# Three projections moved ahead of a stage boundary, filler matmuls with zeros, and a rotation written in two GpSimd instructions

**Trace summary.** The page is one execution under the profiler, slowest core; times in us unless marked ns, Lnnn a source line. Parts: engine busy times, 40 slices in busy tenths (PEclk is TensorE's granted clock), DMA queues, the critical chain, the costliest instruction groups (busy, mean ns, idle before and its releaser), DMA issues. The chain is left out here.

```text
span 1666.6 us, 23640 instructions
## 1 busy us (share of the span) xinstructions
PE 1531.9 (92%) x7335; PEld 1111.4 (67%) x7370; DVE 1063.0 (64%) x2782; ACT 772.2 (46%) x1900; POOL 781.7 (47%) x903
## 2 busy tenths in 40 slices
PE   7989789999999999999997889889899998999998
PEld 6888567787777777547464556556656667855646
DVE  4798567777787776633344777767767865743331
ACT  3556467777777777310122434434444444411110
POOL 4997346656566555201024657647746752210101
PEclk9999999999999999999999999999999999989999
DMA  8534852322332231510022000000000024000000
GB/s 301 185 159 178 331 227 102 127 105 73 133 123 100 102 127 45 229 57 1 1 90 64 1 1 1 1 1 1 1 1 1 1 106 149 1 1 1 13 1 13
DMA packets 38204, 131.35 MB, mean 79 GB/s; under 512 B 6240, under 2 KB 22880, under 8 KB 25664
## 3 DMA queue, kind: packets, MB, share of 16 engines
q1 hardware_dynamic: 38080, 129.85, 20.9%
HBM read 107.81 MB, written 22.02 MB: 78 GB/s over the span
## 5 line engine op out<-in xcount | busy, mean ns | idle before, releaser
L1907 PE MATMUL ps<-big,x_and_work 128*128 128x512 f32 x384 | 191.0, 622 | 0.0
L128 POOL TENSOR_TENSOR x_and_work<-x_and_work 128x512 f32<-128x512 f32 (+1 forms) x22 | 23.9, 1086 | 304.6 <-DVE x_and_work L120 304.0
L912 ACT ACTIVATE x_and_work<-ps 128x512 f32<-128x512 f32 (+1 forms) x68 | 40.6, 597 | 236.2 <-PE ps L802 236.2
L1711 POOL TENSOR_TENSOR x_and_work<-x_and_work 128x512 f32<-128x512 bf16 x64 | 74.2, 1159 | 142.2 <-DVE x_and_work L1754 142.2
L2407 POOL TENSOR_TENSOR big<-big,consts 128x4 f32<-128x4 f32 x64 | 65.7, 1027 | 150.4 <-DVE big L2219 146.5
L1028 DVE TENSOR_TENSOR x_and_work<-ps,x_and_work 128x512 f32<-128x512 f32 (+1 forms) x66 | 45.6, 691 | 139.4 <-PE ps L808 138.6
L1932 PE MATMUL ps<-consts,x_and_work 128*128 128x128 f32 x528 | 86.3, 286 | 50.5 <-POOL x_and_work L1889 26.3
L802 PE MATMUL ps<-x_and_work,side 128*128 128x512 f32 (+1 forms) x272 | 130.2, 601 | 0.0
L808 PE MATMUL ps<-x_and_work,side 128*128 128x512 f32 (+1 forms) x272 | 128.9, 596 | 0.0
L837 PE MATMUL ps<-big,x_and_work 128*128 128x256 f32 (+1 forms) x544 | 125.4, 384 | 0.0
L1326 PE MATMUL ps<-ring,xq 128*128 128x512 f32 x384 | 115.9, 432 | 5.2 <-ACT x_and_work L1468 5.2
(11 more groups left out here) (347 smaller groups left out, 4087.6 us busy)
## 6 DMA issues: line engine op xcount, KB each, us to landing
ring<-blocks SPq DMA_DIRECT2D x48, 1024.0 KB, 4.8
blocks<-ring SPq DMA_DIRECT2D x20, 1024.0 KB, 3.9
wproj<-blocks SPq DMA_DIRECT2D x8, 1024.0 KB, 19.2
side<-in_f_wg SPq DMA_DIRECT2D x2, 2112.0 KB, 11.2
side<-in_f_wu SPq DMA_DIRECT2D x2, 2112.0 KB, 14.7
big<-in_b_wproj SPq DMA_DIRECT2D x1, 4096.0 KB, 29.0
big<-in_f_wd SPq DMA_DIRECT2D x2, 2048.0 KB, 16.5
big<-in_b_wq SPq DMA_DIRECT2D x1, 2048.0 KB, 13.2
```

Source lines behind the costliest of these rows:

```text
L1711: nc.gpsimd.tensor_tensor(sp[:, pair % 2, :], ybf[:, pair % 2, :], mbf[:, pair % 2, :], ALU.add)
L1907: last = nc.tensor.matmul(ps[:, PJ_BANK[u % 2], :], xT[b % 2][:, c, t * P:(t + 1) * P], wt[:, c, cols], start=c == 0, stop=c == HC - 1)
```

**Starting point.**

| what | value |
|---|---|
| median of 3 runs | 1668.01 us |
| the profiled execution's own time | 1668.67 us |
| its span | 1666.6 us |
| PE busy, whole span | 1531.9 us (92%) |
| GpSimd (POOL) busy, whole span | 781.7 us (47%) |
| granted clock, 190.0 to 197.5 us | 1.00 |
| granted clock, 197.5 to 204.3 us | 0.69, PE busy 0.17 us |
| granted clock, 204.3 to 214.0 us | 0.68, PE busy 7.66 us |
| granted clock, 214.0 to 220.0 us | 0.73, PE busy 5.08 us |
| granted clock, 220.0 to 225.0 us | 1.00, PE busy 4.57 us |
| second self attention, 930 to 1330 us | PE busy 360.3 of 400 us, POOL busy 252.9 of 400 us |

**Computes.**

```python
# end of the first sublayer
x = _layernorm(x + _L0_attn_ref(x, ...))
# first cross attention, per batch of 256 rows: 16 heads of 128, 8 groups
ln_out = _ln(hidden_states, ln_w, ln_b)
q = _ln(_fp8_linear_pertensor(ln_out, wq, wq_scale, q_in_scale).reshape(b, s, g, hpg, d), qln_w, qln_b)
k = _ln(_fp8_linear_pertensor(ln_out, wk, wk_scale, k_in_scale).reshape(b, s, g, d), kln_w, kln_b)
# ... v, qx from ln_out and kx, vx from cond likewise; two softmax attentions; output projection
# second self attention: rotary embedding of the first 64 of 128 columns of every q and k head
def apply_rope(x, pos):
    x1, x2, rest = (x[..., :half], x[..., half:ROPE_DIM], x[..., ROPE_DIM:])     # half = 32
    return jnp.concatenate([x1 * cos - x2 * sin, x1 * sin + x2 * cos, rest], axis=-1)
```

**Modification.** Units k0, k1 and q0 of the first batch are projected at the end of `attn0` into banks 4, 5 and 7, and the first two are squared and summed there; matmuls with zeros into bank 0 are put into the tail's waits and around the units. `xattn0` starts with these units in their banks, begins q1 and kx as the next ones, and moves the work on the v and qx inputs and a memset into its slots. In `attn1` the rotation's three multiplications become one over the doubled rows, and the addition reads the second product with its halves swapped; the tables are laid out to fit.

```diff
     high_ready, high_sent, low_ready, *sent = g.sems("a_high a_high_copied a_low a_sent0 a_sent1 a_sent2")
-    var_in, rstd_in_ready, z_ready, zt_ps, ln_ready, yin_ready, step_ready = g.sems(
-        "a_var_in a_rstd_in a_z a_zt_ps a_ln a_yin a_step")
+    var_in, rstd_in_ready, z_ready, zt_ps, ln_ready, yin_ready, step_ready, xq_ready = g.sems(
+        "a_var_in a_rstd_in a_z a_zt_ps a_ln a_yin a_step a_xq")
     xT = w.f32(HC, S)
...
     z, lnT, yin, xq, step_in, s_in = g.b_in
+    UNITS, UNIT_BANK = [("k", 0), ("k", 1), ("q", 0)], (4, 5, 7)
+    unit_sq, unit_ss = g.b_units
+    unit_ps, unit_squared, unit_meansq = g.b_unit_sems
     SPLIT = [("proj", m) for m in range(4)] + [("q", m) for m in range(4)] + [("qx", m) for m in range(4)]
...
     parts = g.ring[:, :].rearrange("p (s h n) -> p s h n", s=RING, h=2)
+    blocks = g.ring[:, :].rearrange("p (s h k n) -> p s h k n", s=RING, h=2, k=HC)
     def whole(kind, m):
...
                 last.then_inc(zt_ps, 1)
+            def unit(i):
+                kind, t = UNITS[i]
+                j = EARLY.index(kind)
+                if t == 0:
+                    pe.wait_ge(xq_ready, j + 1)
+                    pe.wait_ge(g.block_loaded[j], 16)
+                if i == 1:
+                    pe.wait_ge(y_taken, B)
+                for k in range(HC):
+                    for part in range(2):
+                        last = nc.tensor.matmul(ps[:, UNIT_BANK[i], :],
+                                                xq[:, EARLY_AT[j], k * S + t * P:k * S + (t + 1) * P],
+                                                blocks[:, j, part, k, :],
+                                                start=k == part == 0, stop=k == HC - 1 and part == 1)
+                last.then_inc(unit_ps, 1)
+            def zeros(count):
+                for _ in range(count):
+                    nc.tensor.matmul(ps[:, 0, :], g.zerosb, g.mask_sparse, start=True, stop=True)
             def beside(b, s):
...
                 behind(n // NH, n % NH)
+                zeros({66: 3, 68: 4, 70: 3}.get(n, 0))
+            unit(0)
+            unit(1)
+            zeros(4)
+            unit(2)
+            zeros(10)
         @block.scalar
...
                     copy_high(SPLIT_SLOT.index(n - 1))
+            for i in range(2):
+                act.wait_ge(unit_ps, i + 1)
+                nc.scalar.activation(unit_sq[:, i], ps[:, UNIT_BANK[i], :], ACT.Square).then_inc(unit_squared, 1)
         @block.vector
...
                     input_step(n - STEP_IN)
+            for i in range(2):
+                dve.wait_ge(unit_squared, i + 1)
+                after(nc.vector.tensor_reduce(unit_ss[:, i], unit_sq[:, i].rearrange("p (h d) -> p h d", h=4),
+                                              AX_X, ALU.add))
+                nc.vector.scalar_tensor_tensor(out=unit_ss[:, i], in0=unit_ss[:, i], scalar=1.0 / P,
+                                               in1=g.eps[:, 0:4], op0=ALU.mult,
+                                               op1=ALU.add).then_inc(unit_meansq, 1)
         @block.gpsimd
...
                 nc.gpsimd.drain()
-                nc.gpsimd.tensor_tensor(xq[:, j], s_in[:, i], step_in[:, i], ALU.subtract)
+                nc.gpsimd.tensor_tensor(xq[:, j], s_in[:, i], step_in[:, i], ALU.subtract).then_inc(xq_ready, 1)
             norm(3)
...
     block_loaded = g.block_loaded
-    pj_ps, ring_out, sq_ready, ms_ready, rr_ready, qn_ready, tq_ps = g.sems(
-        "b_pj b_ring_out b_sq b_ms b_rr b_qn b_tq")
+    IN_FRONT, SQUARED = 3, 2
+    pj_ps, sq_ready, ms_ready = g.b_unit_sems
+    ring_out, rr_ready, qn_ready, tq_ps = g.sems("b_ring_out b_rr b_qn b_tq")
     sc_ps, sm_ready, p_ready, pt_ps, pt_ready, o_ps = g.sems("b_sc b_sm b_p b_pt_ps b_pt b_o")
...
     qn = w.f32(2, HG * P)
-    sq = w.f32(2, HG * P)
+    w.at += 2 * HG * P
+    sq, ss = g.b_units
     pr = w.f32(2, 512)
...
     rs = w.f32(2, 8)
-    ss = w.f32(2, HG)
+    w.at += 2 * HG
     rr = w.f32(2, HG)
...
-    units = [(0, "kx", 0, 0, -5), (0, "k", 0, 0, -5), (0, "k", 0, 1, -4), (0, "q", 0, 0, -3), (0, "q", 0, 1, -3),
+    units = [(0, "k", 0, 0, -5), (0, "k", 0, 1, -5), (0, "q", 0, 0, -4), (0, "q", 0, 1, -3), (0, "kx", 0, 0, -3),
              (0, "vx", 0, 0, -2), (0, "v", 0, 0, -1), (0, "v", 0, 1, -1)]
...
         if slot < 0:
-            return [(0, "qx")] if slot == FIRST else []
+            return [(0, kind) for at, kind in ((-5, "v"), (-3, "qx")) if slot == at]
         b, n = slot // NTASK + 1, slot % NTASK
         return [(b, kind) for kind in SOURCES if STEP[kind] == n and b < B]
-    inputs = [(0, "v")] + [e for slot in range(FIRST, NSLOT) for e in inputs_at(slot)]
+    inputs = [e for slot in range(FIRST, NSLOT) for e in inputs_at(slot)]
     def rounded(b, kind):
...
             for n in begun(slot):
-                project(n)
+                if n >= IN_FRONT:
+                    project(n)
             if 0 <= slot - 2 < NSLOT:
...
             for n in begun(slot):
-                if n in norm_of:
+                if n in norm_of and n >= SQUARED:
                     squares(n)
...
             norm_stats(nc, g, after, r, st, mv, NT, var_ready)
-        nc.vector.memset(vx, 0.0).then_inc(cleared, 1)
-        input_step(*inputs[0])
         for slot in range(FIRST, NSLOT + 3):
...
             for u in begun(slot):
-                if u in norm_of:
+                if u in norm_of and u >= SQUARED:
                     unit(u)
+            if slot == -3:
+                nc.vector.memset(vx, 0.0).then_inc(cleared, 1)
             if slot in (NSLOT + 1, NSLOT + 2):
...
             norm_end(nc, g, r, mv, rstd, rows_of(g, b, NT), NT).then_inc(rows_normed, 1)
-        round_in(*inputs[0])
         for slot in range(FIRST, NSLOT + 3):
...
     def rotate(eng, rows, tables, room, heads):
-        a, c = (room[:, i, 0:heads * 64].rearrange("p (h d) -> p h d", h=heads) for i in range(2))
-        def table(lo, hi):
-            return tables[:, lo:hi].unsqueeze(1).to_broadcast([P, heads, hi - lo])
-        eng.tensor_tensor(a, rows[:, :, 0:64], table(0, 64), ALU.mult)
-        eng.tensor_tensor(c[:, :, 0:32], rows[:, :, 32:64], table(64, 96), ALU.mult)
-        eng.tensor_tensor(c[:, :, 32:64], rows[:, :, 0:32], table(96, 128), ALU.mult)
+        both = room[:, :, 0:heads * 64].rearrange("p i (h d) -> p i h d", h=heads)
+        eng.tensor_tensor(both, rows[:, :, 0:64].unsqueeze(1).to_broadcast([P, 2, heads, 64]),
+                          tables.rearrange("p (i d) -> p i d", i=2).unsqueeze(2).to_broadcast([P, 2, heads, 64]),
+                          ALU.mult)
         eng.drain()
-        return eng.tensor_tensor(rows[:, :, 0:64], a, c, ALU.add)
+        a, c = (both[:, i].rearrange("p h (k d) -> p h k d", k=2) for i in range(2))
+        return eng.tensor_tensor(rows[:, :, 0:64].rearrange("p h (k d) -> p h k d", k=2), a, c[:, :, ::-1, :],
+                                 ALU.add)
     def rotate_unit(eng, u):
...
                   Carve(g.room, HC * S).f32(2, HC * S))
+        g.b_units = (Carve(g.work, 7168).f32(2, 512), Carve(g.work, 12832).f32(2, 4))
+        g.b_unit_sems = g.sems("b_pj b_sq b_ms")
         g.block_loaded = g.sems("b_block0 b_block1 b_block2")
...
     cos, sin = np.cos(ang), np.sin(ang)
-    z["rope"] = np.concatenate([cos, cos, -sin, sin], 1).astype(np.float32).reshape(3, P, P).transpose(1, 0, 2)
+    z["rope"] = np.concatenate([cos, cos, sin, -sin], 1).astype(np.float32).reshape(3, P, P).transpose(1, 0, 2)
     gains = []
...
         a = i["L1_attn_" + n]
-        gains.append(np.concatenate([a[:64], a[32:64], a[:32]]))
+        gains.append(np.concatenate([a[:64], a[:64]]))
     z["d_gains"] = np.stack(gains)
```

**Forecast.** The prediction took a chain of latencies through all engines to bound the cross attention's start, and TensorE's waits for the rotation the second place. 1668 - 6.5 - 4.5 = 1657 us, range 1649 to 1665.

**Effect.** Run time stayed within half a per cent, down by 0.39%.

| what | before | changed |
|---|---|---|
| median, first comparison, 14 runs each | 1666.76 us | 1659.68 us |
| lowest to highest | 1662.62 to 1672.27 | 1654.26 to 1666.15 |
| ratio, 95% interval | | 0.9961 (0.9947 to 0.9974) |
| span of the profiled execution | 1666.6 us | 1658.5 us |
| first cross attention: block's start to first scores | 204.36 to 224.34: 20.0 us | 204.56 to 224.11: 19.6 us |

The changed kernel took 7.1 us less. Timed once more further down, the same code took 0.1 us less than the kernel before (1663.35 against 1663.49 us), so the table of stages matters more here than the total.

The account below looks back on a forecast made before the run.

Parts of the forecast that it names:

- forecast 4.5 us less in TensorE's waits: Second self attention: the shorter rotation saves half of about 9 us, since other waits end soon after.
- estimated at 1.28 us: GpSimd's rotation in the second self attention: one instruction of 512 columns at 1.28 us, 0.37 us less in 64 rotations.
- 25 waits times 0.37 us: Second self attention: about 25 TensorE waits for the rotation, each 0.37 us shorter, give 9 us; half counted, 4.5 us.
- The other waits: Second self attention: waits ending soon after the rotation's take over, so only half of 9 us is gained.
- forecast 7 us less with three projections moved ahead of the boundary: Start of cross attention: k0, k1 and q0 run in an existing wait, so the chain to first scores loses 7 us.
- q1 and kx still have to be projected, normed and turned, some 12 to 13 us: Start of cross attention: the chain left before the first scores, in place of 20 us from 204.4 to 224.3.
- the zeros' help to the clock: Around the cross attention's boundary: taken as small, since PE waits again right behind the zeros.
- The last ten zeros: End of the first self attention: may hold the block open about 1 us longer, against the 7 us less.
- the 6.5 that it took: Start of cross attention: net gain of 6.5 us, after 7 us less and about 1 us for the last zeros.
- the class within 0.5%: Whole kernel: time changes by no more than 0.5%, chance 0.31.
- the one that it held likeliest: Whole kernel: faster by over 0.5%, chance 0.64.

**Why the prediction was half right.**

All numbers of stages come from nine traces: one of the kernel before, two of the changed kernel, two with the rotation alone, and one each of the units alone, the memset later, zeros at the new block's start, and the units without zeros.

| kernel | start of cross attention | second self attention, of it low clock | stages behind, of it low clock |
|---|---|---|---|
| before | 20.0 us | 552.2, 17.1 | 265.6, 6.8 |
| units alone (old rotation) | 19.6 | 552.1, 17.1 | 260.6, 1.8 |
| rotation alone | 20.0 | 546.5, 15.4 | 270.4, 11.9 |
| rotation alone, again | 18.9 | 544.4, 13.7 | 262.3, 3.4 |
| changed | 19.6 | 546.0, 15.3 | 264.0, 5.1 |
| changed, again | 17.0 | 546.6, 15.3 | 264.0, 5.2 |
| changed, memset later | 15.1 | 545.6, 15.3 | 270.4, 11.9 |
| changed, zeros at the block's start | 15.8 | 545.8, 13.6 | 263.9, 5.1 |
| changed, without zeros | 17.3 | 546.5, 15.4 | 270.4, 11.9 |

The start runs from the opening of the cross attention's block to its first scores. "Of it low clock" is an estimate of the time lost there: over windows of 5 us, the missing share of the granted clock times the window, summed, without the last 15 us of the execution, where TensorE has little or nothing left to do.

The main cause of the measured 7.1 us is the rotation in the second self attention: the traces show it by stage, and no repeated total confirms it. The first pair of traces, kernel before and changed kernel, is 8.1 us apart. Of these 6.2 us lie in the second self attention and 1.6 us in the stages behind, whose code the change does not touch; 0.4 us lie at the start of the cross attention, and they are taken back by a block that opens 0.4 us later, counted from the last projection of the first self attention (9.13 us against 8.69). The middle, from the first scores of the cross attention to the second self attention, took 624.5 and 624.4 us.

- **The rotation, forecast 4.5 us less in TensorE's waits: borne out, with the clock on top.** The wide multiplication was estimated at 1.28 us and took 1.27, and the stage is 5.5 to 7.8 us shorter in all seven traces with the new rotation than in the two with the old. Less the time at low clock it took 535.0 and 535.1 us with the old rotation and 530.3 to 532.2 with the new: 2.8 to 4.8 us less by this estimate, about the half of 25 waits times 0.37 us that was counted. The rest, 1.7 to 3.5 us, is clock, which the forecast left out: 17.1 us were lost to it in both traces with the old rotation and 13.6 to 15.4 in those with the new. That the rotation itself brought this is not shown. The other waits do step in, as forecast: TensorE's wait for VectorE's scaled probabilities rose from 10.6 to 20.1 us while that for the rotation fell from 26.3 to 18.7. The two sides of this do not sum to the gain, so how the 0.37 us passes through the ring of waits is not settled by these rows.
- **The start of the cross attention, forecast 7 us less with three projections moved ahead of the boundary: wrong.** Against the 20.0 us of the trace before, it gave 0.4 us in the first trace and 3.0 in the second, and the old start itself took 18.9 us in one of its three traces. The step that failed is "q1 and kx still have to be projected, normed and turned, some 12 to 13 us". It took 17 to 19.6 us. Two costs were left out. The memset of 1.76 us was moved from a moment when VectorE waited into the chain; with the memset one slot later the start took 15.1 us, against 17.0 at the same clock, so it cost 1.9 us. And the clock stayed low behind the boundary: the granted clock was 0.65 at 204.3 to 214 us in the first trace and 0.82 in the second, and 2.6 us lie between their starts. The forecast took the zeros' help to the clock as small and named no cost of a low clock in its 12 to 13 us. With 20 more zeros inside the new block the granted clock was 1.00 throughout and the start took 15.8 us with the memset still in the way; less the 1.9 us of the memset that is 13.9, an estimate, since no run has both. So about 1 us more than the forecast chain stays unexplained.
- **The last ten zeros, forecast to hold the block open about 1 us longer: measured 0.4 us**, all zeros together (9.1 us from the last projection to the block's opening with them, 8.7 with the units but no zeros, 8.7 in the kernel before). The forecast's own terms, 7 less and 1 more, give 6 us and not the 6.5 that it took; nothing hangs on that half.
- **The stages behind, not forecast at all.** They hold the same code in all nine traces and took 260.6 to 270.4 us. The difference is the clock: less the time at low clock, 258.5 to 258.9 us are left in every trace. That scatter is more than the change is worth. With the rotation alone the 24 runs fall in two groups, 10 at 1655.7 to 1660.3 us and 14 at 1665.3 to 1668.8, with none between; the trace with 262.3 us behind is of the first group and that with 270.4 of the second. Not all of it is scatter, though: some 140 to 160 us behind the end of the second self attention the granted clock fell in all seven traces with the new rotation, for a loss of 1.7 us each, and in neither trace with the old one. The changed kernel and the kernel before at that place (us, busy of PE, PEld, DVE, ACT, POOL, granted clock, DMA share, GB/s):

```profile
1539.00:1544.00 5.00, 5.00 (x25) 4.38 (x25) 3.85 (x27) 1.51 (x2) 2.73 (x3) 0.72 0.02 3
```

```profile
1549.00:1554.00 5.00, 5.00 (x30) 4.59 (x31) 3.84 (x27) 1.52 (x2) 2.74 (x3) 1.00 0.00 0
```

The forecast total of 1657 us lay near the measured 1659.7 partly by luck: 11 us less were forecast and 7.1 measured, with a start that gave next to nothing and, in its place, a clock that was low for less time in the second self attention and behind it. The change of 0.4% also lies in the class within 0.5%, to which the forecast gave a chance of 0.31, and not in the one that it held likeliest.

So the 6 us of the rotation are shown in its stage and are not shown in the total. The kernel before with the new rotation alone measured 0.9994 and 0.9992 of its time, with intervals that reach over 1. The changed kernel measured 0.9961 (0.9947 to 0.9974) in the first comparison and 0.9995 (0.9977 to 1.0013) in the second; the intervals do not meet. Sessions differ: 12 of the 64 later runs of the kernel before were above 1666 us, against 7 of 14 in the first comparison. But there is a sign that the new rotation also makes the long form of what follows more frequent: in the later sessions, on one chip, the mean granted clock of an execution was 0.980 or lower in 14 of 24 with the rotation alone and in 16 of 64 of the kernel before. With the units as well it was 5 of 12, and 2 of 14 in the first comparison, so what sets the frequency stays open. The Trainium skill says of this clock, on the page TensorE: Matmul & The Clock Gate, Part 1, that it is run-variable: the same kernel shows different numbers of slow matmuls in different runs. Pairs of traces of one code agree, with 2.6 us between two starts and 8.1 us between two ends (270.4 and 262.3). The same section puts the penalty of the ramp at a kernel's start at under 1% of a typical kernel span. The low stretches compared here lie inside the kernel, and their 8.1 us are 0.5% of 1660 us, as large as what was to be measured.

**What to carry to other kernels.**

Work moved into a wait shortens a chain only if nothing that used that wait is pushed into the chain in exchange: list what every engine did there (here a memset on VectorE), and give it a place behind the last instruction that someone waits for. Filling the wait ahead of a boundary did not lift TensorE's clock behind it (0.68 before, 0.65 and 0.82 after), as the chain there was still made of waits; look at the clock where the next matmuls run. When a change is worth half a per cent, compare the stage it touches in several traces, since untouched stages of this kernel scatter by more. Before calling such a difference a gain, take the time at low clock out of each stage: here that left 258.5 to 258.9 us of stages that had taken 260.6 to 270.4.

**What the runs showed of the hardware.**

- GpSimd's small power (128 x 4) took 1.0 us alone and 3.06 to 3.07 us in five traces in which VectorE's memset of 128 x 2048 f32 began 0.3 us behind it; it ended 0.1 us behind the rounding instructions that follow the memset. In the run with the memset later it took 1.01 us, with all three rounding instructions beside it. A GpSimd instruction of 1.16 us that was already running when that memset began (216.96 against 217.13 us) was not held up. The Trainium skill, SBUF — State Buffer, section Who interferes with whom, has VectorE instructions with at most one input in the memory, outside the two-port modes, not contend with GpSimd. The memset has no input, so by that rule it should leave the power alone unless it runs in such a mode, which its row does not tell. The traces do not show it left alone: in the first one the power began at 215.78 us, by its usual 1.01 us it would have ended at 216.79, and the first rounding instruction came only at 217.75. So something in the time of the memset (216.07 to 217.83) kept the power running, and the rounding instructions by themselves do not lengthen it. From the run with the memset later:

```profile
214.52 0.29 DVE L1799 TENSOR_SCALAR x_and_work<-x_and_work 128x512 bf16<-128x512 bf16 x1
214.69 1.01 POOL L1739 TENSOR_TENSOR x_and_work<-x_and_work,consts 128x4 f32<-128x4 f32 x1 [1.15 <-DVE x_and_work L1623]
...
215.26 0.29 DVE L1801 TENSOR_SCALAR room<-room 128x512 bf16<-128x512 bf16 x1
```

The longer power cost the start nothing, as VectorE reached the multiplication that needs it only after its end.
- A multiplication of 512 columns with two repeated operands took 1.27 us on GpSimd, as the line through 256 (0.73) and 128 columns (0.46) has it, and reading a product with its halves swapped cost nothing (726 against 727 ns).
- With 20 zeros of 512 columns in waits, 2.75 us and 1.89 us of TensorE's time, one trace had a granted clock of 1.00 through a stretch (204.3 to 214 us) that had 0.65 and 0.82 in the two traces of the changed kernel without them.
- The stages behind the second self attention, the same code in nine traces, took 258.5 to 258.9 us plus what the low clock cost by the estimate above (1.8 to 11.9 us).
